# Router work moved into the last attention group of a cross-attention and mixture-of-experts kernel

## The chip, the cores and the metric

The kernel is one program on one core of a Trainium2 chip. Its metric is the device time of one execution in microseconds (us), the median over several runs. Five engines work side by side: TensorE (PE, with its weight loads as PEld), VectorE (DVE), ScalarE (ACT), GpSimd (POOL) and SyncE (SP), which only issues DMAs. Each runs its own queue of instructions in order and waits on semaphores for the others.

## The reference

```
x = x + attention(layernorm(x), ctx)           x [4, 512, 256], ctx [4, 1024, 128], 16 heads of 16
      self (causal, 512 keys) and cross (1024 keys) attention, y = self + cross, y @ Wp + bp
h = layernorm(x)                               no scale, no bias
r = h * rsqrt(mean(h^2) + 1e-6) / sqrt(256) * router_scale
logits = r @ router_w                          8 experts
the two best experts of each row, their probabilities renormalised, times per_expert_scale
x = x + sum over those two: weight * ((gelu(h @ gate0) * (h @ gate1)) @ linear_w)
```

All of it is float32.

## The kernel before

The program has four blocks, one behind the other, and at the end of each the engines wait for all the others: attention, router inputs, routing, experts. A block frees its buffers and semaphores when it ends.

**Attention** (`build_attention`). After a front part that normalises x and projects q, k, v, the work goes through `NG` = 16 groups of four heads, four groups to a batch. A group has `STEPS` = 12 steps of 128 keys: 4 of self and 8 of cross attention. In one step TensorE computes four score tiles (`scores`, L888 and L892), ScalarE takes their exponentials (L634), and TensorE multiplies the probabilities of two steps before with the values (`weigh`, L909). Beside that TensorE computes all scores of the next group once more, and VectorE takes their maxima (`largest`, L684). The last group has no next one, so there this second stream is missing. The order of all jobs that use the three PSUM banks `ps_max` is written out in `MAX_JOBS`: a job waits until VectorE has read the bank of the job three places before it. In steps 3 and 7 of a group the sums of a finished half are turned (`turn_sums`, L924) and divided (`normalise`, L691 and L698), and GpSimd adds the cross part of y to the self part (`add_cross`, L582). The last group's cross sums come after its last step. SP loads the stacks of group n + 2 during group n, and behind them, one piece a group, the weights of the experts into `w_gate` and `w_down` (`load_weights`, L491): 16 pieces, of which the last three come in group 13.

**Router inputs** (`build_router_inputs`). SP loads x again, Wp, the bias and the router's weights. GpSimd adds the bias to x (L1106). ScalarE copies y of a batch into one tile (L1128), TensorE turns it (L1204), ScalarE copies it out (L1121), TensorE multiplies it with Wp (L1212), VectorE adds the product to x, giving x1 (L1154), and measures mean and variance of each row (L1158, L1161). Only when all four batches are measured comes one root for all of them: one square root by ScalarE (L1133) and a reciprocal with a correction by VectorE. Then x2, the normalised x1, is made (L1169), its squares are summed (L1175), it is turned and multiplied with the router's weights, and a second root gives the factor of the logits. SP stores x1 and x2 for the experts.

**Routing** (`build_routing`) is a chain of small VectorE instructions from L1367 on, that finds the two experts of each row and the place of each row in the experts' tiles. **Experts** (`build_experts`) runs 39 tiles of 128 rows; its TensorE part begins with a wait for all expert weights.

Of the kernel before, what the change touches and what calls it, by code (L numbers as in the profile page):

```python
# [45 lines left out]
ROOT_STEPS = 6  # L46

# [182 lines left out]
TOPK = 2  # L230
HID = 512
# [53 lines left out]

def max_jobs(n):

    if n < 0:
        return [("unit", 0, u, c) for u in range(UNITS) for c in chunks_of(u)]
    if n == NG:  # L290
        return [("sums", NG - 1, 1)]
    jobs = []
    for step in range(STEPS):
        jobs += [("sums", n - kind, kind) for kind in SUMS_STEP if SUMS_STEP[kind] == step and n >= kind]
        if n < NG - 1:
            jobs += [("unit", n + 1, u, c) for u in units_of_step(step) for c in chunks_of(u)]
    return jobs
# [20 lines left out]
def build_attention(nc, a, scr, y_all, w_gate, w_down, experts_loaded):  # L318
    with ExitStack() as ctx:
# [14 lines left out]
        for g in (12, 8):  # L334
            xnT.append(y_all[:, g:g + 4, :, :].rearrange("p g q f -> p (g q f)").rearrange("p (c t) -> p c t", c=CH))
# [29 lines left out]
        y_cross = sb("y_cross", [P, QT, GH, D])  # L365
        ps_max = [ctx.enter_context(nc.psum_tensor(f"ps_max{i}", [P, T], F32)) for i in range(MAX_BANKS)]
        ps_bank = [ctx.enter_context(nc.psum_tensor(f"ps_bank{i}", [P, T], F32)) for i in range(BANKS)]
        ps_sum = ctx.enter_context(nc.psum_tensor("ps_sum", [P, T], F32))

# [33 lines left out]
        inv_ready, y_added = sem("inv_ready"), sem("y_added")  # L403

# [23 lines left out]
        def _(sp):  # L428
# [64 lines left out]
            pieces = [(e, which) for e in range(E) for which in range(2)]  # L493
            for n in range(NG - 2):
# [5 lines left out]
                load_weights(*pieces.pop(0))  # L500
# [4 lines left out]
            for piece in pieces:  # L505
                load_weights(*piece)

        @block.gpsimd
        def _(pool):
# [68 lines left out]
            def add_cross(n):  # L578

                reached_apart(pool, max_done, MAX_AT["sums", n, 1] + 1, pool_passed)  # L580
                y = y_all[:, n, :, :]
                pool.tensor_tensor(y, y, y_cross[:, :, :, :].rearrange("p q j d -> p q (j d)"), ALU.add)\  # L582
                    .then_inc(y_added, 1)

            def group(n, slot, k, prev, nxt):
# [6 lines left out]
                reached_apart(pool, masked, (n + 1) * KS * GH, pool_passed)  # L592
                if prev:
                    add_cross(n - 1)
                    reached_apart(pool, y_added, n, pool_passed)
                if nxt:
# [80 lines left out]
        def _(dve):  # L677
# [8 lines left out]
            def normalise(n, kind):  # L686
# [6 lines left out]
                if kind:  # L693
                    reached(dve, y_added, n)
                    out = y_cross[:, :, :, :]
                else:
                    out = y_all[:, n, :, :].rearrange("p q (j d) -> p q j d", j=GH)
# [57 lines left out]
            join(0)  # L755
            joins = {last_unit(n, 1) + (JOIN_AFTER if n < NG - 1 else 0): n for n in range(1, NG)}
            for at, job in enumerate(MAX_JOBS):
# [4 lines left out]
                if job[0] == "unit":  # L762
                    largest(*job[1:])
                else:
                    normalise(*job[1:])

        @block.tensor
        def _(pe):
# [157 lines left out]

            def group(n, slot, k, prev, nxt):
# [12 lines left out]
                for step in range(STEPS):  # L940
# [15 lines left out]
                    if step < KS:  # L956
                        for i in range(0, GH, LANES):
# [7 lines left out]
                            between(step, i + 1)  # L965
                    else:
                        for i in range(GH):
# [3 lines left out]
                            between(step, i)  # L971

# [28 lines left out]
            turn_sums(NG - 1, 1)  # L1001

NT = B * T // P
SLOT_TILES = NT * TOPK + E - 1
DUMP = B * T


def build_router_inputs(nc, a, y_all, x2_rows, out_rows, logits):
    with ExitStack() as ctx:
        def sb(name, shape, dt=F32):  # L1010
            return ctx.enter_context(nc.sbuf_tensor(name, shape, dt))

        def sem(name):
            return ctx.enter_context(nc.semaphore(name))

        wp = sb("wp", [P, CH, C])
        wr = sb("wr", [P, CH, E])
        wr_scaled = sb("wr_scaled", [P, CH, E])
        router_scale = sb("router_scale", [P, CH])
        bp_row = sb("bp_row", [P, C])  # L1020
        zero_rows = sb("zero_rows", [P, C])
        ident = sb("ident_c", [P, P])
        x1 = sb("x1", [P, NT, C])
        y_in = [sb(f"y_in{i}", [P, QT, C]) for i in range(2)]
        x2 = [sb(f"x2_{i}", [P, QT, C]) for i in range(2)]
        turned = [sb(f"turned{i}", [P, CH, T]) for i in range(2)]
        squares = sb("squares", [P, C])
        stats = sb("stats_c", [P, QT, 6])
        mean_var = sb("mean_var_c", [P, NT, 2])
        square_sum = sb("square_sum", [P, NT])  # L1030
        rstd = sb("rstd_c", [P, NT])
        rms = sb("rms_c", [P, NT])
        rms_scaled = sb("rms_scaled", [P, NT])
        root = sb("root_c", [P, 3, NT])
        ps_T = [ctx.enter_context(nc.psum_tensor(f"ps_T{i}", [P, T], F32)) for i in range(CH)]
        ps_o = [[ctx.enter_context(nc.psum_tensor(f"ps_proj{s}{i}", [P, 2, C], F32)) for i in range(QT // 2)]
                for s in range(2)]
        ps_l = ctx.enter_context(nc.psum_tensor("ps_logits", [P, NT, E], F32))

        loaded, bias_loaded, consts, wr_ready = sem("loaded_c"), sem("bias_loaded"), sem("consts_c"), sem("wr_ready")  # L1040
        x_loaded = [sem(f"x_loaded_c{i}") for i in range(2)]
        y_copied, T_ready, T_copied = sem("y_copied"), sem("T_ready"), sem("T_copied")
        products, x_biased, x1_ready = sem("products_c"), sem("x_biased"), sem("x1_ready")
# [670 lines left out]
```

## Time and profile before

| | |
|---|---|
| median of 3 runs | 1006.38 us (1005.38 to 1007.11) |
| the profiled execution | 1000.25 us |
| its span, first to last instruction | 998.5 us, granted TensorE clock 0.951 |
| PE busy | 903.8 us, 91% |
| DVE busy | 632.9 us, 63% |
| ACT busy | 477.5 us, 48% |
| POOL busy | 284.4 us, 28% |
| data moved by DMA | 101.99 MB |

The shares are means over stages of different kinds; TensorE is busy for nearly all of attention and experts and for little of what is between. The stages stand in the rows below by their times from the start of the span: the last group's cross steps end at 657.76 us, the router inputs begin at 666.84, the routing at 714.4, the experts at about 745 us.

### The profile page before, as it was taken

How to read it: one execution, taken by the hardware profiler on the slowest of the kernel's cores; microseconds unless marked ns; L12 is line 12 of the kernel's file. 1: busy time of each engine (PE TensorE's matmuls, PEld its weight loads, DVE VectorE, ACT ScalarE, POOL GpSimd, SP SyncE). 2: the span in 40 equal slices, each digit the busy share in tenths (PEclk: the TensorE clock that was granted, in tenths of full speed). 3: DMA queues.
4: the chain of work that ended last, by engine and by line, in shares of the span. 5: the costliest groups of instructions: out<-in, count | busy, mean ns of one | idle time of the engine just before them, and what ended most of it. 6: DMA issues, size and time to landing. Idle time of an engine off the chain costs nothing. (4 is left out here: it accounts for less than half of the span.)

```text
span 998.5 us, 16660 instructions
## 1 busy us (share of the span) xinstructions
PE 903.8 (91%) x5131; PEld 468.2 (47%) x5132; DVE 632.9 (63%) x1258; ACT 477.5 (48%) x1006; POOL 284.4 (28%) x500
## 2 busy tenths in 40 slices
PE   6899989999999999999999999957629999999994
PEld 3455444444444444444444444326625666666662
DVE  4657787888888888878878887308661233233321
ACT  3522176777677677766766676852202111111110
POOL 7001023122321232123122212212133445554542
PEclk9999999999999999999999999978558999999997
DMA  8699844245333543454345324024101222222221
GB/s 294 213 318 285 316 164 77 69 114 118 75 101 83 139 76 80 103 118 78 93 89 126 78 68 115 2 68 149 63 3 35 46 43 42 47 46 44 42 48 16
DMA packets 65012, 101.99 MB, mean 102 GB/s; under 512 B 12048, under 2 KB 39440, under 8 KB 63920
## 3 DMA queue, kind: packets, MB, share of 16 engines
q1 hardware_dynamic: 55184, 90.09, 33.1%
q0 software_dynamic: 9760, 11.05, 6.7%
q8 instruction: 35, 0.57, 0.2%
q14 instruction: 33, 0.27, 0.1%
HBM read 63.72 MB, written 36.83 MB: 101 GB/s over the span
## 5 line engine op out<-in xcount | busy, mean ns | idle before, releaser
L684 DVE TENSOR_REDUCE neg_max<-ps_max 128x1 f32<-128x512 f32 (+3 forms) x768 | 428.4, 617 | 56.9 <-PE ps_max L785 30.6
L634 ACT ACTIVATE probs<-ps_bank 128x512 f32<-128x512 f32 (+3 forms) x768 | 363.4, 554 | 140.4 <-PE ps_bank L892 86.9
L791 PE MATMUL ps_max<-k_cross,q_cross 48*128 48x512 f32 x512 | 205.7, 464 | 12.2 <-DVE neg_max L684 1.1
L909 PE MATMUL ps_sum<-probs,values 128*32 128x512 f32 (+3 forms) x1536 | 187.1, 561 | 0.1
L892 PE MATMUL ps_bank<-q_cross,k_cross 50*128 50x512 f32 x512 | 169.3, 439 | 1.3 <-issue 0.9
L1609 PE MATMUL ps_gate<-w_gate,xT_e 128*128 x312 | 150.0, 604 | 1.1 <-ACT xT_e L1566 1.1
L892 PEld LDWEIGHTS ps_bank<-q_cross,k_cross 50*128 50x128 f32 x512 | 85.6, 188 | 90.3 <-ACT probs L634 68.7
L791 PEld LDWEIGHTS ps_max<-k_cross,q_cross 48*128 48x128 f32 x512 | 87.5, 186 | 77.6 <-DVE neg_max L684 66.6
L1569 ACT ACTIVATE gelu<-ps_gate 128x512 f32<-128x512 f32 x39 | 23.3, 597 | 181.8 <-PE ps_gate L1609 181.8
L1587 DVE TENSOR_SCALAR y_out<-ps_y,slot_weight 128x256 f32<-128x256 f32 x39 | 18.9, 484 | 123.6 <-PE ps_y L1625 123.6
L776 PE MATMUL ps_max<-k_self,q_self 48*128 48x128 f32 (+3 forms) x256 | 82.2, 372 | 6.8 <-DVE neg_max L684 3.3
L888 PE MATMUL ps_bank<-q_self,k_self 50*128 50x512 f32 (+3 forms) x256 | 81.3, 394 | 1.7 <-issue 1.7
L1542 POOL DMA_INDIRECT out_rows<-y_out,rows_out x39 | 62.5, 1601 | 69.7 <-DVE y_out L1587 69.7
L1609 PEld LDWEIGHTS ps_gate<-w_gate,xT_e 128*128 128x128 f32 x312 | 55.4, 192 | 45.7 <-issue 44.4
L1625 PE MATMUL ps_y<-w_down,hiddenT 128*128 x312 | 75.5, 386 | 0.9 <-DVE hiddenT L1583 0.9
L575 POOL TENSOR_SCALAR_AFFINE_SELECT probs<-probs 128x256 f32<-128x256 f32 x128 | 52.2, 408 | 82.7 <-ACT probs L634 73.0
L1625 PEld LDWEIGHTS ps_y<-w_down,hiddenT 128*128 128x128 f32 x312 | 60.2, 193 | 25.6 <-issue 19.3
L556 POOL DMA_DIRECT2D q_self<-shift_rows x32 | 18.2, 571 | 184.6 <-ACT shift_rows L621 184.6
L545 POOL CAST neg_parts<-neg_max 128x16 fp32r<-128x16 f32 x32 | 6.3, 196 | 208.7 <-DVE neg_max L703 151.3
L888 PEld LDWEIGHTS ps_bank<-q_self,k_self 50*128 50x128 f32 x256 | 43.2, 186 | 44.2 <-issue 30.2
L776 PEld LDWEIGHTS ps_max<-k_self,q_self 48*128 48x128 f32 x256 | 42.7, 184 | 35.6 <-DVE neg_max L684 24.8
L783 PE MATMUL ps_max<-mask_q,mask_rows 64*128 64x128 bf16 x256 | 52.1, 228 | 0.0
(209 smaller groups left out, 948.0 us busy)
## 6 DMA issues: line engine op xcount, KB each, us to landing
k_cross<-scr_kc SPq DMA_DIRECT2D x96, 128.0 KB, 4.6
w_gate<-in_gating_w SPq DMA_DIRECT2D x8, 1024.0 KB, 4.8
q_self<-scr_q SPq DMA_DIRECT2D x96, 64.0 KB, 2.2
k_self<-scr_k SPq DMA_DIRECT2D x96, 64.0 KB, 2.2
q_cross<-scr_qc SPq DMA_DIRECT2D x96, 64.0 KB, 2.2
values_in<-scr_v SPq DMA_DIRECT2D x16, 384.0 KB, 6.4
scr_kc<-w_gate SPq DMA_DIRECT2D x8, 512.0 KB, 6.0
scr_kc<-w_down SPq DMA_DIRECT2D x8, 512.0 KB, 6.5
```

The costliest lines, as they stand in the source:

```text
L575: pool.affine_select(out=tiles, in_=tiles, compare_op=ALU.is_ge, fill=0.0, base=0, pattern=[[0, 2], [1, P]], channel_multiplier=-1).then_i ...
L634: act.activation(probs[step % PROBS][:, head_at(step, i), off:T], bank("score", n, step * GH + i)[:, off:T], ACT.Exp, scale=SCALE)\
L684: dve.tensor_reduce(neg_max[kind][:, c, at:at + 1], scores, AX.X, ALU.max, negate=True).then_inc(max_done, 1)
L776: pe.matmul(take_max_bank("unit", n, u, 0)[:, 0:(t + 1) * P], rounded(q_self[n % 2][rows, h % LH, t * P:(t + 1) * P]), rounded(k_self[n % ...
L783: pe.matmul(out[:, t * P:(t + 1) * P], mask_rows[half, LANE:LANE + P], mask_q[half, 0:P], start=False, stop=False)
L791: pe.matmul(take_max_bank("unit", n, u, c)[:, :], rounded(q_cross[n % 2][rows, h % LH, t * P:(t + 1) * P]), rounded(k_cross[n % 2][rows, h ...
L888: ins = pe.matmul(out[:, off:T], rounded(k_self[slot][rows, h % LH, off:off + P]), rounded(q_self[slot][rows, h % LH, off:T]), start=True, ...
L892: ins = pe.matmul(out[:, :], rounded(k_cross[slot][rows, h % LH, off:off + P]), rounded(q_cross[slot][rows, h % LH, :]), start=True, stop= ...
L909: ins = pe.matmul(ps_sum[h * VW:(h + 1) * VW, cols], values[slot][:, step, h * VW:(h + 1) * VW], probs[step % PROBS][:, h, cols], start=fi ...
L1542: pool.indirect_dma_start(out_rows, bass.IndirectOffsetOnAxis(rows_out[:, s, :], 0), y_out[s][:, :], None, compute_op=ALU.add).then_inc(ad ...
L1609: ins = pe.matmul(ps_gate[s][j][:, :], xT[s][:, c, :], w_gate[:, bass.ds(e * (CH * 2 * HID) + (c * 2 + j) * HID, HID)], start=(c == 0), st ...
L1625: ins = pe.matmul(ps_y[s][:, :], hiddenT[s][:, c, :], w_down[:, bass.ds(e * (HC * C) + c * C, C)], start=(c == 0), stop=(c == HC - 1))
```

## The change

The block of router inputs is gone. Its work becomes jobs of the attention block that use the `ps_max` banks, in the same written order:

- `ROUTER_STEP` gives the jobs that TensorE does behind a step of the last group, `ROUTER_TAIL` those behind its last step. `turn_y` and `turn_x2` turn half of a batch, `product` multiplies two row tiles with Wp, `logits` a whole batch with the router's weights. Batches 0 to 2 are handled in the steps, save for the end of batch 2 and the logits of 1 and 2; batch 3, whose last group this is, in the tail.
- VectorE alone reads the banks: it copies the turned tiles, adds the products, measures each batch and normalises it with a root of its own (`NORM_BEHIND` says behind which job).
- A root is taken by VectorE alone: a seed by integer arithmetic on the bits, then three rounds, 12 instructions that wait for one another.
- The sums of squares go. The mean square of the normalised row is computed as var / (var + eps).
- `y_all` is laid out by batch and rows, so the copy of y before turning goes, and x2 is written over y.
- x1 and the turned tiles lie where the weights of experts 6 and 7 belong. Those are therefore loaded when the last logits have been read; Wp, the bias and the zero rows lie in stacks that the last group doesn't need.
- GpSimd adds the bias to x in the last group, and SP loads x and the small weights in group 13.

Cut to its core:

```diff
+TURN_Y, PRODUCT, TURN_X2, LOGITS = "turn_y", "product", "turn_x2", "logits"
+ROUTER_STEP = {3: pair(TURN_Y, 0), 4: [(PRODUCT, 0, 0)], 5: [(PRODUCT, 0, 1), (TURN_Y, 1, 0)], 6: [(TURN_Y, 1, 1), (PRODUCT, 1, 0)],
+               7: [(PRODUCT, 1, 1), (TURN_Y, 2, 0)], 8: [(TURN_Y, 2, 1), (PRODUCT, 2, 0)], 9: [(PRODUCT, 2, 1), (TURN_X2, 0, 0)],
+               10: [(TURN_X2, 0, 1), (TURN_X2, 1, 0)], 11: [(TURN_X2, 1, 1), (LOGITS, 0)]}
+ROUTER_TAIL = pair(TURN_X2, 2) + [("sums", NG - 1, 1), (LOGITS, 1), (LOGITS, 2)] + pair(TURN_Y, 3) + pair(PRODUCT, 3) + pair(TURN_X2, 3) + [(LOGITS, 3)]
...
     if n == NG:
-        return [("sums", NG - 1, 1)]
+        return ROUTER_TAIL
...
+            jobs += ROUTER_STEP[step] if step in ROUTER_STEP else []
...
 SP, attention:
-            pieces = [(e, which) for e in range(E) for which in range(2)]
+            pieces = [(e, which) for e in range(E - 2) for which in range(2)]
...
+                if n == NG - 3:
+                    load_router_inputs()
...
+            for b in range(B):
+                store_rows(out_rows, x1, b, x1_ready)
+                store_rows(x2_rows, x2, b, x2_ready)
+            sp.wait_ge(rows_stored, 16 * 2 * (B + 1))
+            sp.wait_ge(max_done, MAX_AT[LOGITS, B - 1] + 1)
+            for e in range(E - 2, E):
+                for which in range(2):
+                    load_weights(e, which)
...
 GpSimd, last group, behind its masks:
+                if not nxt:
+                    pool.wait_ge(bp_loaded, 16)
+                    add_bias(0)
                 if prev:
                     add_cross(n - 1)
...
+                    for b in range(1, B):
+                        add_bias(b)
...
 VectorE:
+            def copy_turned(job):
+                kind, b, c = job
+                dve.wait_ge(max_ready, MAX_AT[job] + 1)
+                dve.tensor_copy(turned[TURNED.index((kind, b)) % 2][:, c, :], max_bank(*job)[:, :]).then_inc(max_done, 1)
...
+            def measure_x1(b):
+                dve.wait_ge(max_done, MAX_AT[PRODUCT, b, 1] + 1)
+                dve.sem_inc(x1_ready, 1)
+                for j in range(QT):
+                    ins = dve.bn_stats(stats[:, j, :], x1[b][:, j, :])
+                link(ins)
+                for j in range(QT):
+                    ins = dve.bn_aggr(mean_var_c[:, b * QT + j, :], stats[:, j, :])
+                link(ins)
+
+            def root_of(out, var, eps):
+                n = out.shape[1]
+                r, t, whole = root_c[:, 0, 0:n], root_c[:, 1, 0:n], root_c[:, 2, 0:n].bitcast(I32)
+                link(dve.tensor_scalar(r, var, eps, None, ALU.add))
+                link(dve.tensor_scalar(whole, r.bitcast(I32), 1, None, ALU.logical_shift_right))
+                link(dve.tensor_scalar(out.bitcast(I32), whole, -1.0, ROOT_SEED, ALU.mult, ALU.add))
+                for _ in range(ROOT_ROUNDS):
+                    link(dve.tensor_tensor(t, out, out, ALU.mult))
+                    link(dve.scalar_tensor_tensor(t, t, -0.5, r, ALU.mult, ALU.mult))
+                    link(dve.scalar_tensor_tensor(out, t, 1.5, out, ALU.add, ALU.mult))
...
+            def find_rms():
+                var = mean_var_c[:, :, 1]
+                link(dve.tensor_tensor(rms[:, :], rstd_c[:, :], rstd_c[:, :], ALU.mult))
+                link(dve.tensor_tensor(square_mean[:, :], var, rms[:, :], ALU.mult))
+                root_of(rms[:, :], square_mean[:, :], RMS_EPS)
+                link(dve.tensor_scalar(rms[:, :], rms[:, :], float(C) ** -0.5, None, ALU.mult))
...
+            NORM_BEHIND = {(TURN_Y, 1, 1): 0, (TURN_Y, 2, 1): 1, (TURN_X2, 0, 1): 2, (PRODUCT, 3, 1): 3}
...
 TensorE, behind the last score and weigh of a step of the last group:
+                            if i == GH - 1 and not nxt and step in ROUTER_STEP:
+                                for job in ROUTER_STEP[step]:
+                                    router_job(job)
```

## Rows read from the trace of the kernel before

**Rows 1.** Busy time by stretch (us from the span's start), clock, DMA share, GB/s.

```profile
core 0: us, PE busy (x) PEld busy (x) DVE busy (x) ACT busy (x) POOL busy (x), PEclk, DMA share, GB/s
638.96:657.76 18.80, 18.80 (x120) 6.58 (x116) 0.68 (x2) 16.65 (x34) 1.41 (x3) 1.00 0.00 1
657.76:660.80 3.04, 0.66 (x4) 0.42 (x4) 0.68 (x2) 0.60 (x1) 0.72 (x1) 1.00 0.00 0
660.80:666.84 6.04, 0.00 (x0) 0.00 (x0) 0.00 (x0) 0.00 (x0) 0.00 (x0) 0.63 0.00 0
666.84:714.08 47.24, 37.62 (x192) 33.64 (x192) 30.66 (x104) 14.83 (x23) 10.05 (x7) 0.75 0.45 148
694.70:710.00 15.30, 14.07 (x65) 13.30 (x66) 10.98 (x45) 4.16 (x7) 0.00 (x0) 0.50 0.39 138
714.08:744.50 30.42, 8.55 (x49) 8.03 (x49) 25.54 (x66) 1.59 (x2) 9.55 (x17) 0.50 0.00 0
```

**Rows 2.** TensorE in order of time, last group: start, us, what, count.

```profile
638.96 0.73 PE L892 MATMUL ps_bank<-q_cross,k_cross 50*128 50x512 f32 x4
639.62 0.64 PE L909 MATMUL ps_sum<-probs,values 128*32 128x256 f32 x8
640.21 1.96 PE L892 MATMUL ps_bank<-q_cross,k_cross 50*128 50x512 f32 x4
642.10 0.43 PE L909 MATMUL ps_sum<-probs,values 128*32 128x128 f32 x8
642.45 1.68 PE L892 MATMUL ps_bank<-q_cross,k_cross 50*128 50x512 f32 x4
```

**Rows 3.** ScalarE in order of time, last group.

```profile
646.30 10.34 ACT L634 ACTIVATE probs<-ps_bank 128x512 f32<-128x512 f32 x20 [0.27 <-PE ps_bank L892]
```

**Rows 4.** GpSimd in order of time; in brackets the idle time before it.

```profile
660.06 0.72 POOL L582 TENSOR_TENSOR y_all<-y_all,y_cross 128x256 f32<-128x256 f32 x1 [19.15 <-DVE y_cross L698]
666.85 0.20 POOL L1095 MEMSET ident_c<- 128x128 f32 x1 [6.06 <-POOLq L319]
...
671.90 9.31 POOL L1106 TENSOR_TENSOR x<-x,bp_row 128x1024 f32 x4 [4.16 <-DMA bp_row<-in_bp]
```

**Rows 5.** VectorE in order of time, last sums to routing.

```profile
659.17 0.26 DVE L691 RECIPROCAL inv<-ps_max 128x16 f32<-128x16 f32 x1 [12.63 <-PE ps_max L924]
659.46 0.42 DVE L698 TENSOR_TENSOR y_cross<-ps_max,inv 128x256 f32<-128x256 f32 x1
672.69 3.91 DVE L1146 TENSOR_SCALAR wr_scaled<-wr,router_scale 128x8 f32<-128x8 f32 x2 [12.80 <-DMA router_scale<-in_router_scale]
676.51 1.28 DVE L1154 TENSOR_TENSOR x<-ps_proj,x 128x512 f32<-128x512 f32 x2
677.82 1.41 DVE L1158 BATCH_NORM_STATS2 stats_c<-x 128x6 f32<-128x256 f32 x4
...
679.43 1.26 DVE L1154 TENSOR_TENSOR x<-ps_proj,x 128x512 f32<-128x512 f32 x2
...
693.20 1.38 DVE L1169 TENSOR_SCALAR x<-x,mean_var_c,rstd_c 128x256 f32<-128x256 f32 x4
...
711.22 0.17 DVE L61 TENSOR_TENSOR root_c<-rms_c 128x16 f32<-128x16 f32 x1
711.43 0.17 DVE L63 TENSOR_TENSOR root_c<-root_c 128x16 f32<-128x16 f32 x1
...
714.41 0.29 DVE L1367 TENSOR_REDUCE top<-logits 128x16 f32<-128x128 f32 x1 [0.33 <-PEq L1009]
```

**Rows 6.** TensorE in order of time, router stage.

```profile
672.79 7.17 PE L1212 MATMUL ps_proj<-wp,turned 128*128 128x256 f32 x32 [0.64 <-ACT turned L1121]
679.79 1.04 PE L1204 MATMUL ps_T<-ident_c,y_in 128*128 128x128 f32 x8
...
694.73 1.96 PE L1204 MATMUL ps_T<-ident_c,x 128*128 128x128 f32 x8 [5.59 <-DVE x L1169]
...
709.95 3.73 PE L1212 MATMUL ps_logits<-wr_scaled,turned 128*128 128x8 f32 x32
```

**Rows 7.** Groups of VectorE instructions, experts: count, busy us, mean ns.

```profile
L1583 DVE COPY hiddenT<-ps_hT 128x512 f32<-128x512 f32 x39 | 27.0, 692 | 34.5 <-PE ps_hT L1618 34.5
```

**Rows 8.** SP's DMA issues in time, and issue-to-landing medians, 600 to 752 us.

```profile
602.38 0.43 SPq L491 DMA_DIRECT2D w_down<-in_linear_w  x1
...
w_down<-in_linear_w SPq DMA_DIRECT2D x1, 512.0 KB, 10.7
```

**Rows 9.** The page's GB/s moved, in 40 equal slices.

```profile
GB/s 294 213 318 285 316 164 77 69 114 118 75 101 83 139 76 80 103 118 78 93 89 126 78 68 115 2 68 149 63 3 35 46 43 42 47 46 44 42 48 16
```

More of the change, by code:

```diff
@@ L230 @@
 TOPK = 2
+NT = B * T // P
+SLOT_TILES = NT * TOPK + E - 1
+DUMP = B * T
 HID = 512
@@ L296, in max_jobs @@
             jobs += [("unit", n + 1, u, c) for u in units_of_step(step) for c in chunks_of(u)]
+        else:
+            jobs += ROUTER_STEP[step] if step in ROUTER_STEP else []
     return jobs
@@ new lines, in add_product @@
+            def add_product(job):
+                _, b, i = job
+                dve.wait_ge(x_biased, b + 1)
+                dve.wait_ge(max_ready, MAX_AT[job] + 1)
+                rows = x1[b][:, 2 * i:2 * i + 2, :]
+                dve.tensor_tensor(rows, max_bank(*job)[:, :].rearrange("p (j c) -> p j c", j=2), rows, ALU.add)\
+                   .then_inc(max_done, 1)
+            def measure_x1(b):
[7 more added lines that the diff above has]
+                link(ins)
@@ new lines, in norm_x1, with copy_logits @@
+            def norm_x1(b):
+                tiles = slice(b * QT, (b + 1) * QT)
+                root_of(rstd_c[:, tiles], mean_var_c[:, tiles, 1], LN_EPS)
+                for j in range(QT):
+                    t = b * QT + j
+                    ins = dve.tensor_scalar(x2[b][:, j, :], x1[b][:, j, :], mean_var_c[:, t, 0:1], rstd_c[:, t:t + 1],
+                                            ALU.subtract, ALU.mult)
+                ins.then_inc(x2_ready, 1)
+            def copy_logits(job):
+                b = job[1]
+                dve.wait_ge(max_ready, MAX_AT[job] + 1)
+                dve.tensor_copy(logits[:, b * QT:(b + 1) * QT, :],
+                                max_bank(*job)[:, 0:QT * E].rearrange("p (j e) -> p j e", j=QT)).then_inc(max_done, 1)
@@ L763, in _ @@
                     largest(*job[1:])
+                elif job[0] == "sums":
+                    normalise(*job[1:])
                 else:
-                    normalise(*job[1:])
+                    router_job(job)
         @block.tensor
@@ L965, in group @@
                             between(step, i + 1)
+                            if i + 1 == GH - 1 and not nxt and step in ROUTER_STEP:
+                                for job in ROUTER_STEP[step]:
+                                    router_job(job)
                     else:
@@ L971, in group @@
                             between(step, i)
+                            if i == GH - 1 and not nxt and step in ROUTER_STEP:
+                                for job in ROUTER_STEP[step]:
+                                    router_job(job)
             pe.wait_ge(consts, 1)
@@ L1236 @@
+            for job in ROUTER_TAIL:
+                if job[0] == "sums":
+                    turn_sums(*job[1:])
+                else:
+                    router_job(job)
 LOWEST = -3.0e38
```

335 lines of the change are left out of this document (126 added, 209 removed).

## The prediction

> **What bounds the kernel now.** I read the table of stretches first, cut where the kind of work changes [rows 1]. The last attention group, batch 3's fourth, runs its cross steps from 638.96 to 657.76 us. TensorE is busy for all of it at the full clock, ScalarE for 16.65 of 18.80 us. Then come 3.04 us in which the last sums are turned, divided and added, 6.04 us in which no engine works, and 47.24 us of router stage, in which VectorE is busy for 30.66 us and no engine is saturated. The routing takes 30.4 us more, and then the experts run. Nothing overlaps these borders, so a microsecond taken out between 638.96 and 714.41 us comes off the end.
>
> Next I read the instructions in order of time. In the last group TensorE waits for ScalarE: 20 exponentials take 10.34 us [rows 3], so a step of four costs 2.07 us, while the four scores need 0.66 us [rows 2] and the eight products with the values about 1.0. So TensorE has about 0.4 us a step to spare, 3.3 us in eight steps, although it reads as fully busy. VectorE has 0.68 busy us in those 18.80 [rows 1].
>
> The 6.04 us gap: GpSimd's next instruction stands behind 6.06 us put down to its own queue, right after its last add [rows 4]. At the following border, where GpSimd had long been done (its bias adds start at 671.90 and take 9.31 us, rows 4), the first VectorE instruction waits only 0.33 us [rows 5]. I take the gap as time that GpSimd needs after its last instruction before it joins the others at the end of a block.
>
> **The change, part by part.** Removed: the block of 47.24 us and one border. Batches 0 to 2 go into steps 3 to 11 of the last group. All copies of turned tiles move from ScalarE to VectorE, both square-root calls move to twelve short VectorE steps, the 16 square sums go.
>
> *The jobs.* On TensorE a turn of four tiles is 0.52 us (1.04 for eight), a product job of four matmuls is 7.17 / 8 = 0.90 us, a logits job of eight is 3.73 / 4 = 0.93 us [rows 6]. In the group there are 6 turns of y, 6 products, 4 turns of x2 and one logits job: 3.1 + 5.4 + 2.1 + 0.9 = 11.5 us. That is far above the 3.3 us to spare, so the group gets longer. On VectorE: a copy 0.69 us [rows 7]; an add 0.64 us and 0.06 for its wait, 0.70 (two in 1.28); measuring a batch 679.43 - 677.82 = 1.61, with a wait 1.65; a linked short step 711.43 - 711.22 = 0.21; four normalisations 1.38, taken as 1.42 with the wait; dividing one set of sums 0.70 [rows 5]. A root is 12 linked steps, 2.52 us, so a norm job is 3.95 us. Its integer shift and integer writes are not in this trace. The nearest rows are the short steps, 0.17 us, and the longest row on so few elements is the reciprocal, 0.26 [rows 5]; I take 0.17. If all 63 short steps of the four roots and the tail took 0.26, they would cost 63 x 0.09 = 5.7 us more. Nothing excludes that they are a little shorter than 0.17, but below that I find no row.
>
> *Which engine sets the pace.* One batch costs VectorE 4 copies, 2 adds, a measurement and a norm, 9.8 us, against 4.2 us of jobs on TensorE. TensorE has three banks for these jobs, and a job waits until the third last has been read, so VectorE can hold TensorE up, and behind it the scores and ScalarE.
>
> *Start.* From 638.96 TensorE does two turns (1.15), scores 0.66, values 0.59, a product 0.90, scores 0.66, values 0.35 (shortened steps, rows 2), a product 0.90: 644.2 us. From here VectorE has always something ready: 5 adds (3.5), 3 measurements (4.95), 10 copies (6.9), 3 norms (11.85), 2 divisions (1.4), one copy of logits (0.2): 28.8 us. I worked the steps through with the bank rule; the longest wait it puts on TensorE is 2.6 us, at batch 2's first turn, and TensorE's last product with the values ends near 671 instead of 657.76 us.
>
> *GpSimd beside it.* Its four bias adds (9.31 us, rows 4) now follow its masks, which end near 639.9: the first runs to 642.3, the old add of y to 643.1, the other three to 650.1. The first norm comes to VectorE at about 648.0. The row that bears on this: the two scalings of the router weights, 128x8 elements, took 3.91 us together [rows 5], and end where two of the bias adds end. So an SBUF-to-SBUF step of VectorE waits for GpSimd's running instruction. I charge 2.1 us once, to 650.1; with no such wait it is 0. The Trainium skill says this more widely: "SBUF — State Buffer", section "Who interferes with whom", lets a VectorE instruction with two SBUF inputs, or in a two-port mode, block against GpSimd instructions that read SBUF, each for a whole instruction. The trace agrees for the scalings, and shows no two-input step beside a bias add; by the rule the roots can meet more than one of the adds (the rival below), without it the sum is 2.1 us less. The chain is then at 644.2 + 28.8 + 2.1 = 675.1 us.
>
> *Tail.* Add of y_cross 0.95 (660.06 and 0.72 behind 659.88, rows 4 and 5); two turns and their copies 2.0; batch 3's two products 1.8; last add 0.70; measurement 1.65; norm 3.95; two turns of x2 2.0, at 1.96 for eight, the half rate, as in this trace after a pause of 5.59 us [rows 6]; here the pause is 6.3 us, and at the full rate it would be 1.04; copy 0.75; 15 linked steps for the mean square's root 3.15, over the logits matmuls, which they hide (their half-rate cost is 1.9); copy of logits 0.2. SP then issues the weights of the last two experts, four DMAs of 0.43 us [rows 8] at 0.47 spacing, 1.9, which also hides the scaling of the logits (0.3). Border 0.35 [rows 5]. Together 19.4: routing starts at 694.5 us. GpSimd's last add is some 18 us ahead of that, so its 6 us are covered.
>
> *Hidden parts.* The x loads (2 MB) take the place of weight loads in group 13; the next need for the queue is its wait at 595.8, about 15 us later. The stores of x1 and x2 lie under the jobs. The last experts' 3 MB have until the first expert matmul, 36 us behind the border; the last two weight loads of before, 1.5 MB, landed within 10.7 us beside stack loads [rows 8], so 3 MB need about 21. With this cover gone, what is left over would stand ahead of the experts.
>
> *Sum.* Routing starts at 694.5 instead of 714.41: 19.9 us less. The profiled execution of before took 1000.25 us (span 998.5, 1.75 around it); it becomes 980.3. The median of the runs is 1006.38, 6.1 above the profiled one; the same difference from it gives **986.5 us**.
>
> **The rivals.**
> *A, the border stays at 6 us.* The gap would not be GpSimd's own but the price of ending this block for whoever is last. For: it appears only at this border, with many semaphores and GpSimd's own DMAs. Against: the trace names GpSimd's queue. Plus 5.9: 992.4.
> *B, more meetings with GpSimd.* If the bias adds and the root steps take turns, all three late adds fall into the first norm's chain: 2 x 2.35 more, 991.2. Against: by my clock only one add is left.
> *C, the jobs are nearly free.* If TensorE's busy time in the group were mostly waiting and VectorE kept up, the group would end at 657.8 and VectorE would have 3.6 us of copies before the tail: routing at 680.8, time 972.8. Against: 28.8 us of VectorE work do not go into the 18.8 us of the stretch.
> *D, the last experts' weights come late.* At the 77 GB/s of one of attention's slices [rows 9], 3.15 million bytes need 41 us: 5 us late, 991.5. Against: nothing else loads then.
> *E, slower than before: the clock.* My waits of 1 to 2.6 us in every second step could drop TensorE to 1.2 GHz from about step 6 on. About 19 us of full-rate work in the group would take 19 us more, and 3 us more in the tail: plus 22, 1008.5. It decides from 20 us of doubled work on. For: between 694.70 and 710.00 the granted clock was 0.50, after a 5.5 us pause, with TensorE busy 14.07 of 15.30 us [rows 1]. Against: the waits I expect are half as long as that pause. The skill's page "TensorE: Matmul & The Clock Gate", section "What's actually happening", says that the half rate is the default and activity releases it; the stretch from 694.70 shows that even busy time can pass at half rate.
>
> **How the numbers follow.** Forecast 0.66, A 0.12, B 0.07, C 0.05, D 0.03, E 0.07. The forecast's own range is 981 to 992 (short steps up, no GpSimd wait and full clock down). Range 977 to 997: it holds A, B and D and leaves out C and E. A difference of 0.2%, 2 us, is about what runs of this kernel can tell from none. Faster: all but E, 0.93; E's centre is 2 us above before, so I give within 0.2% 0.02 and slower 0.05.
>
> **What would show it.** VectorE almost without a pause from about 644 to 675 us; the last product with the values near 671; ScalarE idle between steps; routing's first instruction near 694.5 and 0.3 to 0.5 us behind SP's last weight load; no 6 us hole; x2's last turns at the half rate; the routing still 30.4 us long. Wrong if TensorE, not VectorE, has no pauses; if the hole is there; if the first expert matmul waits for weights.

## The result and the profile after

The changed kernel took 994.71 us (median of 4 runs, 992.88 to 995.74) against 1006.36: a ratio of 0.987, 95% interval 0.9834 to 0.9906. Two later measurements, each on one chip together with the kernel before, gave 0.991 (0.986 to 0.996) and 0.993 (0.989 to 0.997). The medians and ratios leave out the few executions that took over 1.5% more than the fastest of their kernel. The prediction was 986.5 us in a range of 977 to 997. The sign held. The first median lies in the range, the two later ones, 997.47 and 998.61 us, just above it. The gain was 7 to 13 us and not 19.9, and the likeliest case's own range, 981 to 992, was missed.

The table of stretches of the changed kernel, cut at the same places of the work as [rows 1] (columns as there):

```profile
638.90:674.91 36.01, 33.01 (x225) 19.58 (x222) 26.51 (x91) 17.08 (x34) 11.02 (x8) 1.00 0.25 83
674.91:703.66 28.75, 19.85 (x93) 17.15 (x92) 14.70 (x55) 0.60 (x1) 0.72 (x1) 0.63 0.16 53
703.66:705.85 2.19, 0.00 (x0) 0.00 (x0) 0.01 (x2) 0.00 (x0) 0.02 (x1) 0.50 0.62 165
705.85:744.48 38.63, 8.55 (x50) 8.06 (x50) 25.53 (x65) 0.31 (x1) 12.36 (x23) 0.50 0.19 76
```

The last group's cross steps take 36.0 us in place of 18.8; for that 56.3 us of sums, empty stretch and router block have become 28.8, and the border 2.2. TensorE is busy for 33.0 of the 36.0 us, VectorE for 26.5: not the picture that I forecast. In the tail the granted clock is 0.63. The last row is the routing with the first gather: it takes 38.6 us, 3.2 more than before (714.41 to 749.85).

TensorE in order of time, changed kernel:

```profile
638.11 0.85 PE L1093 MATMUL ps_sum<-probs,values 128*32 128x384 f32 x8
...
641.15 1.99 PE L1133 MATMUL ps_max<-values_in,w_down 128*128 128x256 f32 x8
...
650.27 1.97 PE L1133 MATMUL ps_max<-values_in,w_down 128*128 128x256 f32 x8 [1.50 <-issue]
...
672.99 1.92 PE L1093 MATMUL ps_sum<-probs,values 128*32 128x512 f32 x16
674.85 1.09 PE L1124 MATMUL ps_max<-ident_b,y_all 128*128 128x128 f32 x8
675.78 0.60 PE L1108 MATMUL ps_max<-ident_b,sums 128*128 128x128 f32 x4
676.38 4.42 PE L1142 MATMUL ps_max<-wr_scaled,w_down 128*128 128x8 f32 x32
680.65 1.95 PE L1117 MATMUL ps_max<-ident_b,y_all 128*128 128x128 f32 x8
683.43 6.64 PE L1133 MATMUL ps_max<-values_in,w_down 128*128 128x256 f32 x16 [0.83 <-issue]
696.69 1.97 PE L1124 MATMUL ps_max<-ident_b,y_all 128*128 128x128 f32 x8 [6.61 <-DVE y_all L894]
699.49 3.56 PE L1142 MATMUL ps_max<-wr_scaled,w_down 128*128 128x8 f32 x16 [0.83 <-issue]
...
744.48 0.66 PE L1596 MATMUL ps_xT_e<-ident_e,x_in_e 128*128 128x128 f32 x2 [6.81 <-DMA x_in_e<-x_rows,rows_in]
```

The row at 641.15 is one product job. It takes 1.99 us, and the row counts 8 for a job in which the code issues four matmuls (two row tiles, two halves of the sum). A float32 matmul with Wp or the router's weights leaves two records. A turn leaves one: 8 in the two jobs of 674.85. So the 32 records in 7.17 us of [rows 6] were four jobs and not eight. That is my error. A product job costs 1.8 us. The logits jobs are doubled in the same way.

VectorE, then GpSimd, then SP, in order of time, and the landing time of one small load (last line: size, median us to landing), changed kernel:

```profile
643.25 0.69 DVE L864 TENSOR_TENSOR w_gate<-ps_max,w_gate 128x512 f32<-128x512 f32 x1 [2.38 <-PE ps_max L1133]
...
650.09 0.69 DVE L881 TENSOR_SCALAR root_c<-mean_var_c 128x4 f32<-128x4 f32 x1
650.82 0.17 DVE L882 TENSOR_SCALAR root_c<-root_c 128x4 int32<-128x4 int32 x1
...
690.18 0.69 DVE L864 TENSOR_TENSOR w_gate<-ps_max,w_gate 128x512 f32<-128x512 f32 x1 [2.20 <-PE ps_max L1133]
...
703.15 0.19 DVE L901 COPY logits<-ps_max 128x32 f32<-128x32 f32 x1 [0.76 <-PE ps_max L1142]
...
705.85 0.28 DVE L1365 TENSOR_REDUCE top<-logits 128x16 f32<-128x128 f32 x1 [2.19 <-PEq L338]
...
713.45 0.29 DVE L1384 TENSOR_REDUCE total<-probs_d 128x16 f32<-128x128 f32 x1 [3.30 <-issue]
...
643.48 7.04 POOL L658 TENSOR_TENSOR w_gate<-w_gate,values_in 128x1024 f32<-128x1024 f32 x3 [0.27 <-POOL y_all L653]
...
703.42 0.35 SPq L536 DMA_DIRECT2D w_gate<-in_gating_w  x1
...
704.77 0.63 SPq L536 DMA_DIRECT2D w_down<-in_linear_w  x1
705.80 0.33 SPq L1304 DMA_DIRECT2D per_expert<-in_per_expert_scale  x1
...
per_expert<-in_per_expert_scale SPq DMA_DIRECT2D x1, 4.0 KB, 7.6
```

In the first two product jobs VectorE waits for TensorE, 2.38 us before the first add. TensorE has two pauses of 1.50 us in the group (one is the row at 650.27); measure_later below shows what they wait for. The border waits for SP's fourth weight load, as forecast. And there is a wait of 3.30 us in the routing that I didn't forecast.

**Why stages and not totals.** The same attention computations before step 3 of the last group end anywhere from 633.0 to 649.0 us in the traces of this study, with stretches at half clock in different places. So I compare traces from one mark, the start of the products with the values of that step 3 (638.11 us in the trace above), to three others. In the trace of before the mark and the last product with the values are these rows:

```profile
638.18 0.85 PE L909 MATMUL ps_sum<-probs,values 128*32 128x384 f32 x8
...
654.94 2.82 PE L909 MATMUL ps_sum<-probs,values 128*32 128x512 f32 x24
```

| trace | last product with the values ends | routing starts | first expert turn |
|---|---|---|---|
| before | 19.6 us | 76.2 | 111.7 |
| changed, three traces | 36.8, 36.8, 36.8 | 67.7, 67.7, 66.6 | 106.4, 106.8, 105.1 |
| half_products | 34.1 | 57.4 | 96.0 |
| short_roots | 36.8 | 64.9 | 103.7 |
| scale_early | 36.8 | 66.2 | 101.6 |
| weights_in_routing | 36.8 | 65.9 | 101.3 |
| tail_order | 36.8 | 64.7 | 103.6 |
| measure_later | 35.8 | 65.9 | 104.9 |
| before_late_pool | 19.6 | 76.8 | 112.2 |
| before_vector_add | 20.8 | 76.4 | 111.8 |
| combined | 35.8 | 62.6 | 98.0 |
| combined_busy | 35.8 | 59.2 | 94.6 |

The three traces of one and the same changed kernel differ by 1.1 us at the routing and by 1.7 us at the expert turn, so single traces settle no difference smaller than that there; the end of the group is the same to 0.01 us in them. By this table the change is worth 4.9 to 6.6 us. From the first expert turn to the end it is 248.1 us after and 248.7 before, so nothing came back there.

### The profile page after: what moved, and what is told of

It is laid out like the page before. It is cut to its first block and busy times, and to the rows that moved or that the text cites. A ratio compares the mean times of both kernels' runs of the same rounds, so it can differ in the third digit from the quotient of the medians.

```text
span 992.6 us, 16526 instructions
## 1 busy us (share of the span) xinstructions
PE 900.1 (91%) x5131; PEld 464.8 (47%) x5132; DVE 642.3 (65%) x1296; ACT 462.2 (47%) x982; POOL 284.1 (29%) x498
## 3 DMA queue, kind: packets, MB, share of 16 engines
q1 hardware_dynamic: 55184, 90.09, 34.1%
## 5 line engine op out<-in xcount | busy, mean ns | idle before, releaser
L768 DVE TENSOR_REDUCE neg_max<-ps_max 128x1 f32<-128x512 f32 (+3 forms) x768 | 428.4, 616 | 57.4 <-PE ps_max L969 30.7
L1076 PE MATMUL ps_bank<-q_cross,k_cross 50*128 50x512 f32 x512 | 166.8, 442 | 0.9 <-issue 0.9
L1623 PEld LDWEIGHTS ps_y<-w_down,hiddenT 128*128 128x128 f32 x312 | 59.2, 190 | 25.3 <-issue 19.3
```

Source lines behind the costliest of these rows:

```text
L768: dve.tensor_reduce(neg_max[kind][:, c, at:at + 1], scores, AX.X, ALU.max, negate=True).then_inc(max_done, 1)
L1076: ins = pe.matmul(out[:, :], rounded(k_cross[slot][rows, h % LH, off:off + P]), rounded(q_cross[slot][rows, h % LH, :]), start=True, stop= ...
L1623: ins = pe.matmul(ps_y[s][:, :], hiddenT[s][:, c, :], w_down[:, bass.ds(e * (HC * C) + c * C, C)], start=(c == 0), stop=(c == HC - 1))
```

## The experiments

**What the change is worth: after_again and after_third.** No edit.

> The changed kernel once more, timed beside the kernel before on one chip. By the two traces the routing starts 8.6 us earlier (705.85 against 714.41 us) and the program ends 5.9 us earlier, but by the medians of the first runs it is 11.7 us faster. Theory 1: the profiled execution of before (1000.25 us) was a quick one for its chip, and on one chip the difference is 6 to 8 us. Theory 2: the difference is the 11.7 us of the medians and the trace of before is the exception: 11 to 12 us.

> The changed kernel again, beside before, on the chip of the other two. By the stage (step 3 to first expert matmul: 111.7 us before, 106.4 and 106.8 after) it should be 5 us faster; the medians so far said 9 to 12 us. Theory 1: the change is worth the 5 us of the stage, the rest is the scatter of TensorE's clock in attention: a ratio of 0.995 here. Theory 2: something in attention outside the stage is also faster: 0.988 to 0.991 again.

Measured: 997.47 and 998.61 us in medians of 6 and 10 runs, against 1007.91 and 1006.38 (10 runs each); ratios 0.991 and 0.993. By its ratio the first is a difference of about 9 us, between the two theories of after_again. The 1000.25 us of the profiled execution of before was indeed near the quick end: these twenty runs of before reach from 998.68 to 1013.65. The last ratio's interval, 0.989 to 0.997, holds both theories of after_third. What speaks for the 5 us of the stage is the granted clock of each run: at a mean clock of 0.939 or 0.940 seven runs of before took 1006.2 us in the mean, and three of the changed kernel at 0.940 to 0.942 took 1001.1. That is 5 us at equal clock, as in the stages. The rest of the 7 to 13 us is that the changed kernel's runs had the higher clock more often; whether by chance or through something in attention is not settled.

**Who sets the pace in the last group: half_products and short_roots.**

```diff
-                        for c in range(CH):
-                            ins = pe.matmul(out[:, j * C:(j + 1) * C], yT[:, c, ...], wp[:, c, :], ...)
+                        ins = pe.matmul(out[:, j * C:(j + 1) * C], yT[:, 0, ...], wp[:, 0, :], start=True, stop=True)
```

(and the same for the logits)

> The changed kernel with the second half of each product and logits sum left out (one of the two matmuls of each tile), so TensorE does half of that work; VectorE does all of its own. My prediction's theory, VectorE sets the pace of the last group: the last product with the values ends at most 1 us earlier than the 674.9 us of the changed kernel. Rival, TensorE sets it: a product job costs 1.8 us at the full clock and a logits job 1.85, six products and one logits job lose 6.3 us in the group, and the end comes 5 to 6.5 us earlier; behind it the two logits jobs and batch 3's products, at the half rate, lose another 5 us.

```diff
-ROOT_ROUNDS = 3
+ROOT_ROUNDS = 1
```

> The changed kernel with one correction round in place of three in each root of VectorE: 6 linked steps of 0.2 us less in each norm, so the roots are less exact. VectorE sets the pace of the last group: three norms lose 3.6 us there, and the last product with the values ends about 3.6 us earlier. TensorE sets the pace: it ends within 0.3 us of where it did, and only the tail, with its norm and its last root, gets 2.4 us shorter.

Measured: taking six linked steps, 1.2 us, from each of the three norms in the group moved its end by 0.0 us; only the tail got 2.8 us shorter. Of these, 1.2 are the norm of batch 3, and 1.35 are its products, which took 5.29 us in place of 6.64 because more of them ran at the full clock; the shorter last root gained nothing, as the last logits are behind it anyway. Halving TensorE's products moved the end of the group by 2.7 us: more than the 1 us of the first theory, and not the 5 to 6.5 of the rival. TensorE, halved version:

```profile
652.55 1.10 PE L1132 MATMUL ps_max<-values_in,w_down 128*128 128x256 f32 x4 [1.50 <-issue]
...
655.68 1.13 PE L1132 MATMUL ps_max<-values_in,w_down 128*128 128x256 f32 x4
658.95 0.88 PE L1117 MATMUL ps_max<-ident_b,y_all 128*128 128x128 f32 x4 [2.14 <-DVE w_gate L864]
...
660.91 1.88 PE L1093 MATMUL ps_sum<-probs,values 128*32 128x512 f32 x8
```

With jobs of 1.1 us the wait appears that my sum had put at batch 2's first turn (2.6 us there, 2.14 here): TensorE wants a bank that VectorE has not read, as the norm of batch 0 stands in front. So the schedule that I worked was near that of a kernel with half the product work. This run also had a stretch at half clock within the group, at 659.2 to 662.6 us: the products with the values took 1.88 us there in place of 1.07, the scores 1.23 in place of 0.74. So without it the gain might have been up to 1.3 us more, an estimate from these rows, and still under the rival's 5. With the real jobs TensorE sets the pace; VectorE is second and close, and by the wait of 2.14 us it holds TensorE up once the jobs are halved.

**The two new waits at the end: scale_early and weights_in_routing.**

```diff
 in load_router_inputs (group 13):
+                sp.dma_start(per_expert[:, :], a["per_expert_scale"]...).then_inc(scale_loaded, 16)
 in build_routing, SP:
-            sp.dma_start(per_expert[:, :], a["per_expert_scale"]...).then_inc(loaded, 16)
```

(the tile and its semaphore are made outside both blocks for this)

> The changed kernel, with the 4 KB load of per_expert_scale issued in group 13 in place of at the start of the routing. Theory: in the changed kernel VectorE waits 3.3 us in the routing because this load stands behind 3 MB of expert weights; then that wait is gone, the border stays at 2.2 us, and the routing is 3.3 us shorter (29.9 in place of 33.2 us). Rival: VectorE waits there for the exponential of ScalarE or something else; then nothing changes.

```diff
 attention, SP, at the end:
-            for e in range(E - 2, E):
-                for which in range(2):
-                    load_weights(e, which)
 routing, SP, behind the load of per_expert_scale:
+            for e in range(E - 2, E):
+                for w, name in ((w_gate, "gating_w"), (w_down, "linear_w")):
+                    m = w.shape[1] // E
+                    sp.dma_start(w[:, bass.ds(e * m, m)], a[name][:, bass.ds(e * m, m)]).then_inc(experts_loaded, 16)
```

> The changed kernel, with the four weight loads of experts 6 and 7 issued by SP in the routing block, behind the load of per_expert_scale, in place of at the end of attention. Theory: both new waits go, the border falls from 2.2 to about 0.4 us and the 3.3 to 3.7 us wait of VectorE in the routing goes: the first expert matmul comes 5 to 5.5 us nearer to the end of step 3's products with the values (106.4 and 106.8 us in the two traces of the changed kernel). Rival: the border's 2.2 us are another price of this block's end and stay: only 3.3 to 3.7 us.

Measured: with the scale loaded early the routing and first gather take 35.4 us (708.84 to 744.24) in place of 38.6, and no wait stands in front of L1380's sum. With the weights behind it the same, 35.4, and VectorE's border is short again:

```profile
700.66 0.29 DVE L911 TENSOR_TENSOR logits<-logits,rms_c 128x128 f32<-128x128 f32 x1
701.28 0.29 DVE L1366 TENSOR_REDUCE top<-logits 128x16 f32<-128x128 f32 x1 [0.33 <-PEq L338]
```

Together 101.3 us to the first expert turn against 105.1 to 106.8. Both theories held. The table has scale_early at 101.6 us with one of the two edits alone: its routing also started 1.5 us nearer to the mark than in the first two traces of the changed kernel, as the clock fell later in its tail, which is not the edit's doing. A 4 KB load that landed in 2.5 us in the trace of before takes 7.6 us when 3 MB were issued ahead of it, and the routing needs it after 4.

**Order in the tail: tail_order.**

```diff
-ROUTER_TAIL = pair(TURN_X2, 2) + [("sums", NG - 1, 1), (LOGITS, 1), (LOGITS, 2)] + pair(TURN_Y, 3) + pair(PRODUCT, 3) + pair(TURN_X2, 3) + [(LOGITS, 3)]
+ROUTER_TAIL = pair(TURN_X2, 2) + [("sums", NG - 1, 1)] + pair(TURN_Y, 3) + pair(PRODUCT, 3) + [(LOGITS, 1), (LOGITS, 2)] + pair(TURN_X2, 3) + [(LOGITS, 3)]
```

(batch 3's turned tiles get a third buffer)

> The changed kernel with the logits of batches 1 and 2 moved behind batch 3's products in TensorE's order, into the pause in which VectorE measures and normalises batch 3 (batch 3's turned tiles get a buffer of their own). Theory 1, order only: the 4.4 us of the two jobs leave the path, batch 3's first turn starts when y is added, 2.3 us earlier. Theory 2, the logits jobs of 8 columns, busy by their records, also count as little work for the clock: without them in front the products of batch 3 run at the full rate, 3.7 in place of 6.1 to 6.6 us, and the turns of y 1.1 in place of 1.95: 5 to 6 us earlier in all.

Measured: the routing starts 3.0 us nearer to the mark than in the changed kernel's first two traces, and 1.9 nearer than in its third. TensorE, this kernel:

```profile
689.31 1.09 PE L1119 MATMUL ps_max<-ident_b,y_all 128*128 128x128 f32 x8 [2.03 <-POOL y_all L655]
691.40 6.51 PE L1135 MATMUL ps_max<-values_in,values 128*128 128x256 f32 x16 [0.99 <-issue]
697.74 4.30 PE L1144 MATMUL ps_max<-wr_scaled,w_down 128*128 128x8 f32 x32
```

Now the turn waits for GpSimd's add and runs at the full rate, but the products still take 6.51 us. The order, theory 1, was forecast to give 2.3 us; that lies between the 1.9 and the 3.0, and one trace shows it no closer. Theory 2 fell in its main part, the products: the logits in front are not needed for them to be slow. The full rate of the turn does not speak for it either, as in the third trace of the changed kernel the same turn took 1.21 us with the logits in front.

**Order in the group: measure_later.**

```diff
-                    if job[2] == 1:
-                        measure_x1(job[1])
...
                 if job in NORM_BEHIND:
+                    measure_x1(NORM_BEHIND[job])
                     norm_x1(NORM_BEHIND[job])
```

> The changed kernel with VectorE's measurement of batches 0 to 2 moved behind the copies of the next turned tiles, directly ahead of the norm. TensorE's two pauses of 1.5 us in steps 6 and 8 are waits for those copies. Theory, TensorE sets the pace and each pause is on the path: the last product with the values comes 2 to 3 us nearer to step 3 (36.8 us in all full versions so far). Rival: VectorE's total work sets the pace (28.8 us in my sum) and its order is of no account: within 0.5 us, with new pauses at the banks.

Measured: 1.0 us in the group. Both pauses go down from 1.50 to 0.83 us, so what was left of each is about a copy of 0.69 us and its hand-over, and a wait of 0.18 us for a bank is new:

```profile
659.65 1.96 PE L1132 MATMUL ps_max<-values_in,w_down 128*128 128x256 f32 x8 [0.83 <-issue]
```

Neither size was right: I had taken the whole pause for the delay. But the mechanism was the first theory's: VectorE's order counted, and its total was again not the bound.

**The 6 us border of before: before_late_pool and before_vector_add.**

```diff
 router block, GpSimd, at its end:
+            pool.wait_ge(logits_ready, 2)
+            pool.memset(zero_rows[:, :], 0.0)
```

> The kernel before, with one GpSimd memset of 128x256 that waits for the last VectorE instruction of the router block, so that GpSimd is the last to finish there. Theory, any block end costs about 6 us after GpSimd's last instruction: the border to the routing grows from 0.33 to 6 us. Rival, the 6 us belong to the end of attention (its many semaphores, its own DMAs): it stays near 1 us.

```diff
 attention, GpSimd, at its end:
-            add_cross(NG - 1)
 attention, VectorE, at its end:
+            y = y_all[:, NG - 1, :, :]
+            dve.tensor_tensor(y, y, y_cross[:, :, :, :].rearrange("p q j d -> p q (j d)"), ALU.add).then_inc(y_added, 1)
```

> The kernel before, with the last add of y_cross (group 15) by VectorE in place of GpSimd, whose last instruction in attention then is the add of group 14, some 17 us earlier. Theory: the empty stretch of 6 us at the end of attention is time that GpSimd itself needs after its last instruction of that block; then it is over before VectorE ends, and the border takes about 0.3 us. Rival: the end of attention costs 6 us whoever is last; then the stretch stays.

GpSimd in order of time, first before_late_pool at the end of the router block, then before_vector_add at the end of attention:

```profile
722.79 0.31 POOL L1111 MEMSET zero_rows<- 128x256 f32 x1 [32.94 <-DVE logits L1192]
723.43 0.14 POOL L1320 IOTA order<- 128x8 f32 x1 [0.33 <-POOLq L1009]
```

```profile
663.87 0.20 POOL L1098 MEMSET ident_c<- 128x128 f32 x1 [21.17 <-POOLq L319]
```

A late GpSimd instruction costs nothing at the router block's end: 0.33 us. At attention's end the 6 us go when GpSimd's last instruction is early: VectorE ends at 663.36 us, and the next block begins at 663.87, 0.51 us later. So the 6 us are GpSimd's own and belong to the end of this block; which of its two suspects it is, the DMAs that GpSimd issues there or the number of semaphores, no run tells apart. That the gain of 5.5 us did not reach the routing (76.4 us from the mark) is a lesson by itself: the logits of the router block took 6.83 us twice, where before the second pair took 3.73 [rows 6], because the half clock was granted from 690.7 us to the end of the block; this and a dip within the group (1.2 us) account for 4.3 of the 5.5.

**All together, and the clock: combined and combined_busy.** combined is weights_in_routing, tail_order and measure_later in one.

> The changed kernel with three edits together: the last experts' weights issued in the routing behind per_expert_scale, batches 1 and 2's logits behind batch 3's products, the measurement of batches 0 to 2 behind the copies. If each keeps the part that it had alone (5.3, 3.0 and 1.0 to 1.7 us) the first expert matmul comes 97 us after step 3's products with the values begin, against 106.4 to 106.8 of the changed kernel and 111.7 of before; in time 9 to 10 us under the changed kernel of the same call. Rival, the moved measurements delay batch 2's norm into the tail, where the logits were its cover: 2 us are lost again.

```diff
+            def keep_busy(n):
+                for _ in range(n):
+                    pe.matmul(ps_bank[0][:, 0:LANE + P], mask_q[:, :], mask_rows[:, :], start=True, stop=True)
...
                 if job[0] == "sums":
                     turn_sums(*job[1:])
+                    keep_busy(28)
                 else:
                     router_job(job)
+                if job == (LOGITS, 2):
+                    keep_busy(28)
```

> combined, with 28 more bf16 matmuls (192 columns, into a score bank that nobody reads any more) behind the last turned sums and 28 behind the logits of batch 2, in TensorE's pauses of the tail. Theory: the pauses and the 8-column logits jobs drop the granted clock, and batch 3's products (6.5 us), the turns of x2 (1.97) and the last logits (3.56) then run at 1.2 GHz on the path; filled, they run at the full rate, 3.7, 1.1 and 1.85 us, and the first expert matmul comes 3.5 to 4.5 us earlier than in combined. Rival: the clock falls all the same, and the fillers only stand in the way: 0 to 3 us later.

Measured: combined 98.0 us to the first expert turn (97 expected), and a median of 993.0 us, ratio 0.989 (0.980 to 0.998) to before. That is 5.6 us under the changed kernel's 998.6 of the same measurement, where I expected 9 to 10; the stages say 7 to 9, and four runs do not settle which. combined_busy has 94.6 us, 3.4 less, and 987.1 us, ratio 0.982 (0.973 to 0.991), the lowest median of the study. TensorE in the tail, combined_busy:

```profile
679.86 2.47 PE L1226 MATMUL ps_bank<-mask_rows,mask_q 128*128 128x192 bf16 x28
682.17 1.04 PE L1115 MATMUL ps_max<-ident_b,y_all 128*128 128x128 f32 x8
684.19 3.69 PE L1131 MATMUL ps_max<-values_in,values 128*128 128x256 f32 x16 [0.99 <-issue]
687.72 3.63 PE L1140 MATMUL ps_max<-wr_scaled,w_down 128*128 128x8 f32 x32
691.21 4.12 PE L1226 MATMUL ps_bank<-mask_rows,mask_q 128*128 128x192 bf16 x28
695.17 1.04 PE L1122 MATMUL ps_max<-ident_b,y_all 128*128 128x128 f32 x8
697.20 1.92 PE L1140 MATMUL ps_max<-wr_scaled,values 128*128 128x8 f32 x16 [0.99 <-issue]
```

Products 3.69 us in place of 6.15 in combined, x2's turns 1.04 for 1.97, last logits 1.92 for 3.55: the full rate held over all three. In every one of the nine other traces of the changed kernel and its variants with all the products, x2's turns took 1.97 us and the last logits 3.55 or 3.56, so this is no scatter. In between the rate did fall once, near the end of the logits of batches 1 and 2 and without a pause in TensorE's rows: the second filling's 28 matmuls behind them took 4.12 us, where the first 28 took 2.47, and when x2's turns came the rate was full again. The Trainium skill's page "TensorE: Matmul & The Clock Gate", section "What's actually happening", has the half rate as the default that activity releases; this pair of runs agrees. It cost 56 matmuls whose result nobody reads. Which of the two fillings is needed was not tried. Of the 3.4 us the traces keep 1.4 at the end: from the first expert turn on combined_busy took 250.2 us and combined 248.3, and about 1 us of that is a later return of the full clock in the first expert matmuls. No run tells whether the fillings had a part in it.

## Why the prediction was right or wrong

**Start, 644.2 us: too early by 2.** VectorE takes up batch 0's second product at 646.20, since the two product jobs in front take 1.9 us each and not 0.90.

**Jobs of 11.5 us on TensorE: wrong, the step that failed.** I divided [rows 6] by matmuls of the code where it counts records, two for each of these. With 1.8 for a product and 1.87 for a logits job the same sum gives 3.1 + 10.8 + 2.1 + 1.9 = 17.9 us. The busy table shows it: 33.0 - 18.8 = 14.2 us more than in a stretch where TensorE had some 3.3 us of waiting inside, 17.5 together. TensorE's own work without that waiting, 15.5, with 17.9 of jobs and its two pauses of 1.5, makes 36.4 us; the group took 36.0.

**Pace by VectorE: wrong with that.** short_roots took from VectorE's chain and gained 0.0 us in the group. My sum of 28.8 us for VectorE was itself good: from 646.20 to 677.45, 31.25 us, it was busy for 26.6, and the linked steps have short gaps between them. That the end of the group was off by only 3.9 us (671 forecast, 674.9 measured) and the end of VectorE's chain by 2.4 (675.1 against 677.45) is in good part luck: the engine that I took for the bound had nearly as much work as the one that is.

**The meeting with GpSimd: 0.5 us, not 2.1.** The first root step took 0.69 in place of 0.17 us, at 650.09, and ended behind GpSimd's last bias add (650.52). It came later than I had it, because of the slower jobs. The Trainium skill's "SBUF — State Buffer", section "Who interferes with whom", lets a VectorE instruction in a two-port mode and one of GpSimd block each other; this row agrees, if the step runs in such a mode, which the trace does not say. The root's steps with two SBUF inputs came after the adds, so none met one, and rival B did not occur.

**Tail, 19.4 us: measured 28.4** (677.45 to 705.85). The largest term is the products, 1.8 forecast and 6.7 measured to the last add's start: 1.9 for the wrong count (they take 3.7 at the full clock), 3.0 for the half clock, which I had charged only to x2's turns. Batch 3's turns with their copies took 5.0 and not 2.0: 2.3 us of waiting behind the logits of batches 1 and 2, which stood on the path (tail_order) and which my sum had put at nothing, and 0.9 for the half clock. The last logits were to be hidden under the linked steps; at 3.56 us they were not, by 0.75 (703.15 behind 702.39). Right were the norm, the linked steps (3.1 us for 15), the turns of x2 (1.97), SP's four loads and the border: 2.5 us from the copy's end to routing, against 2.25.

**The border: right.** The 6 us hole is gone, and before_vector_add shows that it was GpSimd's; rival A, a price for whoever is last, fell.

**"The routing still 30.4 us long": wrong, 33.2.** I asked whether the 3 MB land in time for the experts, and they do. I did not ask who else stands in that queue: the scales' 4 KB.

**The rivals.** C and D did not occur, nor did E: in the group the clock was 1.00 in spite of two pauses of 1.5 us. But the half clock that E speaks of was in the tail, where it cost at least what combined_busy gave back, 3.4 us. E's cause, the pauses, is not shown for it: in the changed kernel the clock fell at 679.2 us, and TensorE's rows have no pause from 660.45 to there.

**The time.** Routing came 8.6 us earlier and not 19.9; the differences of the terms, 2.4 + 3.0 + 4.9 + 0.75 and small ones, make up the 11.3. By cause, estimated from the same terms, about 5 of them are the wrong count (2.4, 1.9 and 0.75), about 4 the half clock (3.0 and 0.9) and 2.3 the logits on the path. After it 3.2 us went to the wait in the routing. What is left is 4.9 to 6.6 us in the stages. Taken from 1006.4 us that makes 999.8 to 1001.5, outside the range. That the first median, 994.7, lies inside it is luck: as far as the granted clocks of the runs show, the rest came from a higher mean clock, which the prediction did not speak of.

## What to carry to other kernels

Before dividing a row by its count, hold the count against the loops of the code: a matmul may stand there twice. When work moves into another engine's order, list what it now stands in front of, small loads in a DMA queue too. On a serial path TensorE's work may run at half clock, here from the first jobs of the tail on, so price it at that rate; filling the pauses with matmuls that nobody reads bought 3.4 us up to the experts. And compare stages from a common mark when whole executions scatter by more than the change is worth.

## What the runs showed of the hardware

In the kernel before, GpSimd needed about 6 us after its last instruction at the end of the attention block, and next to none at the end of the router block (0.33 us). The same attention computations ended 16 us apart between traces, and even 8.3 us apart between three traces of one kernel (633.0, 638.1 and 641.3 us); the traces differ in when and how long the clock was at 1.2 GHz. And the half clock was granted from 679.2 to 689.4 us in the changed kernel, although TensorE was busy for 9.4 of those 10.2 us and had just done 2.8 us of logits jobs, behind attention's work and the turns, without any pause:

```profile
679.20:689.40 10.20, 9.37 (x30) 7.77 (x31) 2.27 (x4) 0.00 (x0) 0.00 (x0) 0.50 0.00 0
```

In before_vector_add it was granted from 693.5 to 715.7 us, over turns and logits jobs for which TensorE was busy 20.9 of those 22.2 us.
